# The finish of an attention tile on VectorE, from ahead of the next batch's maxima to between them and behind the copy of keys and values

### What is the reference?

```python
q = (layernorm(x) @ wq.T + bq)          # 32 batches, 32 queries, 16 heads of 8
k = ctx @ wk.T + bk                     # 257 keys each
v = ctx @ wv.T + bv
attn = softmax(q k^T / sqrt(8))         # per head
x = x + (attn v) @ wo.T + bo
x = x + mix(layernorm(x))               # single tokens
x = x + experts(layernorm(x))           # top 2 of 8
```

### What was edited?

finish_tile is cut into three functions, with the same three instructions and waits. For seven of the eight tiles they are issued one batch later: L1040 (scale_last) behind the first maximum of batch 7, 11, ..., 31, L1044 (scale_keys) behind the third maximum, and L1046 (what is left of finish_tile) behind the copy of keys and values. The last tile's three stay behind the loop.

```diff
-            def maxima(b):
+            def maxima(b, finished=None):
 
                 for g in range(G):
                     dve.wait_ge(scores_done, G * b + g + 1)
                     dve.tensor_reduce(neg_max[b % 2][:, g:g + 1], s_bank[g][:, 0:SKV], AX.X, ALU.max,
                                       negate=True).then_inc(max_ready, 1)
+                    if finished is not None and g == 0:
+                        scale_last(finished)
+                    if finished is not None and g == 2:
+                        scale_keys(finished)
...
-            def finish_tile(i):
+            def scale_last(i):
 
                 dve.wait_ge(spread_done, i + 1)
                 dve.wait_ge(kl_ready, 1)
...
+            def scale_keys(i):
+
                 dve.wait_ge(o_added, BPT * (i + 1))
                 dve.tensor_tensor(keys_part[:], o_bank[:, 128:256], o_ft[:, tile(i)], ALU.mult).then_inc(spread_read, 1)
+
+            def finish_tile(i):
+
                 dve.wait_ge(spread_read, i + 1)
...
             for b in range(B + 2):
+                finished = b // BPT - 1 if b % BPT == 3 and BPT <= b < B else None
                 if b < B:
-                    maxima(b)
+                    maxima(b, finished)
                 if b + 1 < B:
                     keys_values(b + 1)
+                if finished is not None:
+                    finish_tile(finished)
...
                 if b >= 2:
                     take_output(b - 2)
-                    if b - 2 >= BPT and (b - 2) % BPT == 0:
-                        finish_tile((b - 2) // BPT - 1)
+            scale_last(NT - 1)
+            scale_keys(NT - 1)
             finish_tile(NT - 1)
```

### Where does the old version spend its time?

One profiled execution on the slowest core, in us unless ns is written; L12 is line 12 of the kernel. 1 busy time (PEld: TensorE's weight loads), 2 busy tenths in 40 slices (PEclk: granted clock), 3 DMA queues, 4 the chain that ended last, 5 costly groups with the idle time before them and its releaser, 6 DMA issues.

```text
span 255.7 us, 6290 instructions
## 1 busy us (share of the span) xinstructions
PE 214.9 (84%) x2071; PEld 176.0 (69%) x2071; DVE 154.7 (61%) x500; ACT 138.2 (54%) x420; POOL 119.4 (47%) x246
## 2 busy tenths in 40 slices
PE   6499969999999999999667998315999999999800
PEld 6467747777777777767444494214999999999800
DVE  1777836777676768777507446861555565556404
ACT  2369864968788887878810433202544544554300
POOL 3543492354536262633442505057367776774410
PEclk9989997999999999999975999655999999999985
DMA  6569141060423300000000000522112111121025
GB/s 200 204 204 313 67 138 67 3 208 0 110 103 87 120 0 4 3 0 4 1 3 0 1 3 0 123 45 42 34 32 53 41 46 49 40 47 34 3 82 167
DMA packets 10593, 17.12 MB, mean 67 GB/s; under 512 B 1855, under 2 KB 6211, under 8 KB 10562
## 3 DMA queue, kind: packets, MB, share of 16 engines
q1 hardware_dynamic: 8658, 13.59, 17.0%
q0 software_dynamic: 1472, 2.59, 4.5%
q10 hardware_dynamic: 432, 0.54, 0.7%
HBM read 14.07 MB, written 3.10 MB: 67 GB/s over the span
## 4 chain that ended last, share of the span: by engine, by line
PE 68%; DVE 12%; POOL 7%; DMA 5%; issue 4%; ACT 2%; SPq 0%; POOLq 0%; ACTq 0%; DVEq 0%
PE bank L865 16%; PE bank L716 10%; PE bank L706 8%; PE bank L875 8%; PE bank L688 7%; PE bank L746 7%; PE bank L690 5%; DMA planes_sb<-planes 2%; POOL scale_rows L442 1%; PE bank L797 1%; DMA x_tok<-x 1%; DVE stats L916 1%; POOL row_in_tile L494 1%; PE bank L723 1%; PE bank L854 1%
## 5 line engine op out<-in xcount | busy, mean ns | idle before, releaser
L566 ACT ACTIVATE p_sb<-bank,neg_max 128x257 f32<-128x257 f32 x128 | 59.1, 475 | 25.3 <-DVE neg_max L997 15.7
L997 DVE TENSOR_REDUCE neg_max<-bank 128x1 f32<-128x257 f32 x128 | 45.4, 417 | 6.7 <-PE bank L706 6.4
L865 PE MATMUL bank<-slot_ft,w_now 128*128 128x128 f32 x368 | 48.9, 281 | 0.5 <-ACT slot_ft L617 0.4
L865 PEld LDWEIGHTS bank<-slot_ft,w_now 128*128 128x128 f32 x368 | 46.0, 197 | 1.1 <-ACT slot_ft L617 0.7
L432 POOL TENSOR_TENSOR o_half<-o_masked 128x64 f32<-128x64 f32 x32 | 10.2, 320 | 59.4 <-DVE o_masked L1022 59.4
L716 PE MATMUL bank<-ident,p_sb 128*128 128x128 f32 x256 | 34.4, 279 | 1.9 <-ACT pt_sb L575 1.9
L575 ACT ACTIVATE pt_sb<-bank 128x512 f32<-128x512 f32 x64 | 35.2, 612 | 0.7 <-PE bank L716 0.7
L506 POOL DMA_INDIRECT planes<-y_sb,y_row x23 | 23.1, 1007 | 20.4 <-DVE slot_meta L1158 11.9
L716 PEld LDWEIGHTS bank<-ident,p_sb 128*128 128x128 f32 x256 | 30.0, 145 | 2.5 <-ACT p_sb L566 2.2
L706 PE MATMUL bank<-kv_sb,qbd_sb 32*128 32x257 f32 x256 | 26.0, 436 | 3.7 <-DVE kv_sb L1005 3.6
L1194 DVE TENSOR_TENSOR hid_ft<-silu_sb,bank 128x512 f32<-128x512 f32 x23 | 15.8, 688 | 19.6 <-PE bank L865 18.2
(11 more groups left out here) (170 smaller groups left out, 304.2 us busy)
## 6 DMA issues: line engine op xcount, KB each, us to landing
w_sb<-w SPq DMA_DIRECT2D x8, 512.0 KB, 5.0
ctx_sb<-ctx_keys SPq DMA_DIRECT2D x7, 512.0 KB, 4.1
wo_sb<-wo SPq DMA_DIRECT2D x8, 256.0 KB, 5.0
table<-rows_tok SPq DMA_DIRECT2D x2, 520.0 KB
planes_sb<-planes SPq DMA_DIRECT2D x4, 256.0 KB, 4.0
out<-planes_sb SPq DMA_DIRECT2D x2, 256.0 KB, 2.3
x_tok<-x SPq DMA_DIRECT2D x1, 448.0 KB, 5.0
w_sb<-weights ACTq DMA_DIRECT2D x1, 384.0 KB, 3.8
```

The costliest lines, as they stand in the source:

```text
L566: act.activation(p_sb[b % 2][:, g, :], s_bank[g][:, 0:SKV], ACT.Exp, bias=neg_max[b % 2][:, g:g + 1], accum_out=sum_last[:, 0, b, g:g + 1] ...
L865: last = pe.matmul(bank[2 * m + s % 2][:, tile(c)], w01_now[s % 2][:, m, tile(c)], slot_ft[s % 2][:], start=True, stop=True)
L997: dve.tensor_reduce(neg_max[b % 2][:, g:g + 1], s_bank[g][:, 0:SKV], AX.X, ALU.max, negate=True).then_inc(max_ready, 1)
```

### How long did it take before?

| | us |
|---|---|
| median of 3 runs | 256.09 |
| lowest, highest | 254.89, 257.64 |
| the profiled execution, its time | 257.5 |
| its span from first to last instruction | 255.7 |

### Did it help?

Run time went down by 1.4%.

The changed kernel takes 252.38 us, median of 6 executions (250.38 to 255.91); the kernel before, timed beside it, 256.55 (253.39 to 257.64). The ratio is 0.9858, with a 95% interval of 0.9813 to 0.9903: 3.6 us less, between 2.5 and 4.8. The ratios here compare the faster of two kinds of execution alone, while the medians are of all, so the medians differ by 4.2. Timed a second time, on another occasion, it took 252.87 against 255.58, ratio 0.9894 (0.9838 to 0.9950), 2.7 us less. The forecast of 2.9 us (a ratio of 0.989) lies in both intervals.

A forecast was written before the change was run, and what follows sets the result against it. Late maxima behind each tile's finish were taken to delay the next scores; 0.68 + 1.29 + 0.53 + 0.45 = 2.95, say 2.9 us off the 256.09 median gives 253.2 us, own range 252.3 to 254.2, wider 251.8 to 255.1.

The forecast's parts named there:

- The 0.5 us in the chain: Scores of every fourth batch (L706) take 1.15 us instead of 0.65; the fourth head group's two weight loads come late.
- Fillers of 0.20 us: L1040 and L1044 between the maxima cost VectorE 0.20 us each, hidden because ScalarE's exponentials pace the chain.
- The upper bound of 0.31: Dearest price per filler between maxima, from L1044 to L1046 start-to-start; at that price 254.3 us, chance 0.15.
- L1046 behind the copy: L1046 after the keys and values copy starts at +3.08; VectorE is free for the masked output at +3.35, no cost.
- spread_read has 0.35 us left: L1044's work ends at +2.20 and TensorE reaches the weighing of values at +2.60, leaving 0.35 us after the signal.
- Rival 4: The moved spread_read signal comes too late, so TensorE stands before the weighing of values; slower, up to 258.7, chance 0.03.
- Tile by tile: Gains summed over the tiles: 0 at tile 0, 0.68, 1.29, 0.53 and 0.45 after; 2.95, say 2.9 us.
- tile 4's 0.43: The usual gain per tile in the loop, forecast alike for tiles 2, 3 and 4.
- Tile 6: Batch 31, with no scores following; maxima 1.18 behind the scores, gain 0.45 us.
- Tile 5: Batch 27, maxima 1.29 behind the scores; gain 0.43 + 0.10 = 0.53 us.
- Tile 0: Batch 7, where the clock is low from 39.2 to 42.5 and TensorE is busy throughout; gain 0.
- Rival 2: TensorE's clock: one lower-clock stretch fewer or more near the loop's end, 251.8 or 254.6 us, chance 0.08 each.

The follow-up runs named there:

- the list shifted: Changed kernel with twelve one-column activations more on ScalarE ahead of everything; batches 11 to 31 took 66.57 us instead of 66.86.
- the kernel before once more: The kernel before, unedited, profiled a second time with the clock full behind batch 7; 256.71 us.
- the three fillers: Changed kernel with two more copies of L1040's product behind the first maximum of seven batches; 256.14 us, ratio to before 1.0008.

### Why was the prediction right?

*The 0.5 us in the chain is a late fourth group of the scores.* Right: six and two loads became eight, 1.15 became 0.70. The step from "TensorE 100% busy" to "compare equal pieces" carried the whole forecast.

*Fillers of 0.20 us hide in ScalarE's pace.* Right to 0.02 us at every point: +1.27 and +2.13 for the second and fourth maximum (1.28, 2.14), +3.22 for the last sum (3.21), +3.16 for keys and values (3.15), +3.89 for the keys' product (3.89). The two added fillers then cost what the same working gave, 0.39 each tile. The upper bound of 0.31 falls: what follows L1044 starts 0.20 behind it, and its length is 0.28. The Trainium skill (VectorE: DVE Perf Modes, The DRAIN you can't avoid) has a sentence that the next operation does not start until the pipe has emptied, which the prediction read as the full 0.28 for each filler; read so it does not fit. The same section adds that a next operation which is not held starts earlier, and with that the trace agrees.

*L1046 behind the copy costs nothing.* Right: the masked output starts at +3.36, where it was.

*spread_read has 0.35 us left.* Right in kind and nearly in size. L1051 ends 0.38 ahead of the weighing; taking the 0.15 measured from its end to TensorE, 0.23 remain. Rival 4's mechanism exists, as the variant with all three behind the copy shows, and the change stays on the right side of it.

*Tile by tile.* Tiles 1 to 5 were to give 2.50 us between batches 11 and 31. Measured: 69.08 - 66.86 = 2.22. The difference is one term that I had not put into the sum: **the 0.28 us by which ScalarE's first exponential of batch 24 is late.** Before, it lay under the 0.43 us that batch 24 lost anyway. Now nothing covers it, and tile 4's 0.43 gives 0.15 (98.61 in the chain, the 0.94 piece). The same lateness stands in the trace of before (its first exponential of batch 24 starts at 100.38, 0.82 behind its maximum), so it could have been in the sum. Tile 6 gave 0.44 of 0.45 (last sum +3.21 instead of +3.65).

Tile 5 gave its 0.53, but the extra 0.10 that the sum put there is no property of the tile. Two rows of before at batch 27:

```profile
110.24 0.45 DVE L1046 SCALAR_TENSOR_TENSOR att_ft<-last_part,vec_sb,keys_part 128x128 f32<-128x128 f32 x1
...
110.28 0.25 POOL L434 TENSOR_TENSOR o_ft<-o_half 128x32 f32<-128x32 f32 x1
```

At tiles 0 to 4 and 6 of that trace L1046 takes 0.35 and GpSimd's L434, which starts 0.05 behind it, takes 0.41. In the second trace of before batches 15, 19 and 27 have the 0.45 and 0.25, the others the 0.35 and 0.41. So one of the two instructions is held up beside the other, and which one varies from execution to execution; where it is VectorE's, the maxima come 0.10 later. In the changed kernel no L434 runs within half a microsecond of L1056, which takes 0.34 at all seven tiles. The change thus also removes a loss that comes and goes.

*Tile 0.* The 0 was read off one execution whose clock was low there. It is 0 then (the list shifted) and 0.65 when the clock is up (the kernel before once more). That was **mis-sized as a forecast of a median**, since executions of both kinds occur. With it, the sum is 2.22 + 0.44 = 2.7 us under the lower clock and 3.3 under the full one. The intervals of both measurements (3.6 and 2.7 us) hold both sums. That 2.9 comes out between them is in part luck: batch 24 was left out on one side and tile 0 at the full clock on the other.

*The clock.* The two profiled spans differ by 5.8 us, twice what the change makes. The change has 2.2 between batches 11 and 31, 0.4 in the last chain and 0.65 at tile 0. The other 2.5 are found by subtraction, and they lie where the clocks of the two executions differ: 1.0 at batches 7 and 8 (8.33 us before at the lower level, 7.36 before at the full one), 0.3 ahead of batch 7 (38.58 against 38.28), and 1.2 behind batch 31, where TensorE had the full clock at 122 to 125 now, and at 127.9 to 131.2 before the lower one. The changed kernel's own two traces differ as well: the lower stretch ahead of the loop's full clock lies at 12.8 to 16.2 us in one and from 8.3 to 18.6 in the other. Rival 2 was thus at work in this pair of traces, on the good side, and not in a way that belongs to the change: the second trace of before has no lower stretch right behind the loop (the next begins at 134.4), and the three fillers' trace has one (125.6 to 129.1). The Trainium skill (TensorE: Matmul & The Clock Gate, What's actually happening) says that the clock's changes are not tied to the kernel's start; these two traces agree.

### To carry to other kernels

A stretch in which TensorE reads as 100% busy can hold waits of half a microsecond. Take one piece of the chain that repeats, and ask why one of its copies is longer; then work the loop as two chains that meet (here scores, maxima, exponentials, scores; and TensorE's own list), in times relative to one start; here that priced most placements to a few hundredths of a microsecond. Work that doesn't bound belongs into the slack of an engine that is paced by another, but its signals must stay early; and when a loop has been brought to balance, delays that lay under the old loss come out and must be in the sum.

### What was not expected of the hardware?

- Row groups of TensorE run beside each other: the four products of the scores, 257 columns each on 32 rows, take 0.65 us in the chain, and the one product of 256 columns on all rows behind them (L688) 0.63. And lateness of the last is paid one for one: a load 0.44 us late moved the keys' product by 0.44, one 0.04 late by 0.04 (0.65 to 0.68 behind the first load).
- An exponential starts 0.54 us behind its maximum's start where an extra instruction carries the wait (that one at 0.46, the exponential 0.08 behind it), and 0.46 where its own does: 0.08 us for which semaphore comes first in the code.
- A ScalarE instruction started 0.28 us late with all semaphores given, in the same batch in eight traces of different timing, and no longer when twelve instructions were put ahead or the waits swapped. The lateness lies between a wait instruction and the exponential behind it; what causes it is not shown.
- A VectorE instruction (L1046) and a GpSimd one (L434) that start 0.05 us apart do not run freely beside each other: in fourteen pairs VectorE's took 0.45 and GpSimd's 0.25 us four times, and 0.35 and about 0.41 ten times. Apart, L1056 took 0.34.
